# Selective scans dealt to stages by a table of counts, with softplus finished in the mamba stage

### What does this kernel compute?

```python
x = x + 0.5 * ffn(layernorm(x))
x = x + mamba(layernorm(x))
x = x + 0.5 * ffn(layernorm(x))

def ffn(x):                      # I = 1792, int4 weights times group scales
    return (silu(x @ Wg) * (x @ Wu)) @ Wd

def mamba(x):                    # D = 1024, N = 16 states, R = 32
    u, gate = split(x @ W_in.T)
    u = silu(causal_conv4(u) + conv_b)
    dt, B, C = split(u @ Wx.T)   # each through an rmsnorm
    delta = softplus(dt @ Wdt.T + dt_bias)
    # for every t:
    state = exp(delta_t * A) * state + (delta_t * u_t) * B_t
    y_t = sum_n state * C_t
    return ((y + u * D) * silu(gate)) @ W_out.T
```

### Which lines change?

Duos are numbered through all chunks. A table, PLAN, gives for every stage how many are done before its own work and in each tile, turn or gap. Every engine walks its own count. The softplus logarithm moves from the FFN into the mamba stage; VectorE adds it and makes delta*u in four pieces, either at the head of the next FFN or spread over its tiles. B/C rows are loaded by ScalarE's queue instead of SyncE's. The product with C is one instruction of 1024 elements instead of two of 512, and so is the saving of the carried states. GpSimd's layer norm steps work on both token tiles at once.

```diff
+PLAN = {
+    (1, 1): (0, [0, 1, 1, 1, 1, 1, 1, 1, 1, 1, 1, 1, 1, 1]),
+    ("m", 1): (1, [2, 2, 2, 1], [1, 0, 1]),
+    (1, 2): (1, [1, 1, 1, 1, 1, 1, 1, 1, 1, 1, 0, 1, 1, 1]),
+    ("g", 0): (1, [0, 1, 1, 1, 1, 1, 1, 0]),
+    ("m", 2): (1, [2, 2, 2, 1], [1, 0, 1]),
+    (2, 0): (2, [1, 1, 1, 1, 1, 1, 1, 1, 1, 1, 1, 1, 1, 1]),
+    ("g", 1): (1, [0, 1, 1, 1, 1, 1, 1, 0]),
+    (1, 3): (1, [1, 1, 1, 1, 1, 1, 1, 1, 1, 1, 1, 1, 1, 1]),
+    ("m", 3): (1, [1, 1, 1, 0], [0, 0, 0]),
+    (2, 1): (0, [0, 1, 1, 1, 1, 1, 1, 1, 1, 1, 1, 1, 1, 1]),
+    ("g", 2): (1, [0, 1, 1, 1, 1, 1, 1, 0]),
+    (2, 2): (1, [1, 1, 1, 1, 1, 1, 1, 0, 1, 1, 1, 1, 0, 0]),
+}
...
 # ScalarE
+            def load_bc():
+                m = loaded[0]
+                while m < NC * PASSES and m // PASSES < stored[0] and (m < 2 or decayed[0] > PER_PASS * (m - 1)):
+                    c, p = divmod(m, PASSES)
+                    if p == 0:
+                        act.wait_ge(bcst_s, 16 * (c + 1))
+                    if m >= 2:
+                        act.wait_ge(z_s, PER_PASS * (m - 1))
+                    for w in range(2):
+                        act.dma_start(bcr[:, m % 2, w, :, :], ...).then_inc(bc_s[m % 2], 16)
+                    loaded[0] = m = m + 1
...
             def mamba(c, nxt):
...
                 act.wait_ge(ab_s, DT * (c + 1))
                 nc.scalar.activation(y, y, ACT.Exp, scale=-1.0).then_inc(sp_s, 1)
+                duos(behind[2])
                 act.wait_ge(sp_s, 2 * c + 1)
                 nc.scalar.activation(y, y, ACT.Ln, bias=1.0).then_inc(sp_s, 1)
+                stored[0] += 1
+                load_bc()
...
 # VectorE
+            def times_c(d):
...
+                dve.wait_ge(scan_s, 2 * d + 2)
+                if d >= 2:
+                    dve.wait_ge(sum_s, d - 1)
+                nc.vector.tensor_tensor(zbuf[:, h, :, :, :].rearrange("p n s t -> p s n t"), st[:, :, :, :],
+                                        bcr[:, p % 2, 1, QN * h:QN * h + QN, :].unsqueeze(1).to_broadcast([P, 2, QN, T]),
+                                        ALU.mult).then_inc(z_s, 1)
...
 # VectorE, FFN behind a mamba stage
+                if OPENS.get((layer, c)) == "head":
+                    for jj in range(TURNS):
+                        add_log(TAIL[layer, c], jj)
+                    for jj in range(2):
+                        delta_u(TAIL[layer, c], jj)
...
+                    for n in range(IT):
+                        half(n)
+                        if OPENS.get((layer, c)) == "head" and n == 0:
+                            for jj in range(2, TURNS):
+                                delta_u(TAIL[layer, c], jj)
+                        if OPENS.get((layer, c)) == "tiles" and n < TURNS:
+                            add_log(TAIL[layer, c], n)
+                        if OPENS.get((layer, c)) == "tiles" and 2 <= n < TURNS + 2:
+                            delta_u(TAIL[layer, c], n - 2)
...
 # VectorE, FFN tile
-                def half(it, s, pas, jj):
-                    a_part(it, s)
-                    scan(pas, jj, 2 * s)
-                    h_part(it, s)
-                    scan(pas, jj, 2 * s + 1)
-                    times_c(pas, jj, 2 * s)
-                    times_c(pas, jj, 2 * s + 1)
+                def half(n):
+                    parts(min(3 * tiles[n], 1))
+                    a_part(n // 2, n % 2)
+                    parts(min(3 * tiles[n], 1))
+                    h_part(n // 2, n % 2)
+                    parts(max(3 * tiles[n] - 2, 0))
```

More of the change, by code:

```diff
@@ L80 @@
[L80 to L90, removed]
@@ L92 @@
-CROSSED = [(c, PASSES - 1) for c in range(NC - 1)]
-EARLY = [n for n in PREPARED if n and n[0] == "g"]
+PER_PASS = 2 * TURNS
+PER_CHUNK = PASSES * PER_PASS
+DUOS = NC * PER_CHUNK
+STAGES = [(1, 0), ("m", 0), (1, 1), ("m", 1), (1, 2), ("g", 0), ("m", 2), (2, 0), ("g", 1), (1, 3), ("m", 3), (2, 1), ("g", 2), (2, 2), ("g", 3), (2, 3)]
+NEXT = {("m", 0): (1, 1), ("m", 1): (1, 2), (1, 2): ("g", 0), ("m", 2): (2, 0), (2, 0): ("g", 1), ("g", 1): (1, 3), ("m", 3): (2, 1), (2, 1): ("g", 2), (2, 2): ("g", 3)}
@@ new lines @@
+PREPARED = list(NEXT.values())
+EARLY = [n for n in PREPARED if n[0] == "g"]
+TAIL = {b: a[1] for a, b in zip(STAGES, STAGES[1:]) if a[0] == "m"}
+PLAN = {
[12 rows of a table added]
+}
+for stage in STAGES:
+    PLAN.setdefault(stage, (0, [0] * (TURNS if stage[0] == "m" else DT if stage[0] == "g" else IT)) + (([0, 0, 0],) if stage[0] == "m" else ()))
+STARTS = {}
+for stage in STAGES:
+    STARTS[stage] = sum(PLAN[b][0] + sum(sum(part) for part in PLAN[b][1:]) for b in STAGES[:STAGES.index(stage)])
+assert STARTS[STAGES[-2]] == DUOS
@@ new lines, with place @@
+OPENS = {stage: "head" if STARTS[stage] == PER_CHUNK * c else "tiles" for stage, c in TAIL.items()}
+for stage in STAGES:
+    if stage[0] == "g":
+        assert STARTS[stage] >= PER_CHUNK * (stage[1] + 1)
+    if OPENS.get(stage) == "tiles":
+        assert STARTS[stage] + PLAN[stage][0] + sum(PLAN[stage][1][:TURNS + 2]) <= PER_CHUNK * TAIL[stage]
+    if OPENS.get(stage) == "head":
+        assert PLAN[stage][0] == 0 and PLAN[stage][1][0] == 0
+def place(d):
+    c, q = divmod(d, PER_CHUNK)
+    p, q = divmod(q, PER_PASS)
+    return c, p, q // 2, q % 2
@@ L97, in behind @@
+def schedule(ffn, mamba, out):
+    for stage in STAGES:
+        if stage[0] == "m":
+            mamba(stage[1], NEXT.get(stage))
+        elif stage[0] == "g":
+            out(stage[1], NEXT.get(stage))
+        else:
+            ffn(stage[0], stage[1], NEXT.get(stage))
 def behind(stage):
@@ L124, in carried @@
 def carried(c):
-    return 4 * CHUNK_TURNS * sum(1 for b in range(c) if (b + 1) % PER_BATCH)
+    return PER_CHUNK * sum(1 for b in range(c) if (b + 1) % PER_BATCH)
 def first(*values):
@@ L292, in load_stream, with ffn @@
                     load_slices(behind[0], 0, STREAM)
[L294 to L308, removed]
+            def ffn(layer, c, nxt):
                 if layer == 2:
@@ L367, in weigh @@
[L367 to L371, removed]
+                m = STAGES.index(stage)
+                g.wait_ge(var_s, TT * (m + 1))
+                nc.gpsimd.tensor_tensor(rstd, var, neghalf[:, 0:TT], ALU.pow).then_inc(rstd_s, 1)
+                g.wait_ge(rstd_s, m + 1)
+                nc.gpsimd.tensor_tensor(shift, negmean, rstd, ALU.mult).then_inc(shift_s, 1)
@@ L390, in pass_start @@
[L390 to L444, removed]
+                                        ALU.mult).then_inc(w_s, 1)
@@ new lines, in weigh_up_to, with duos, open_chunk, ffn @@
+            def weigh_up_to(d):
+                while weighed[0] < min(d, PER_CHUNK * opened[0]):
+                    weigh()
+            def duos(n):
+                for _ in range(n):
+                    weigh_up_to(summed[0] + 3)
+                    add_up()
+            def open_chunk(stage, where):
+                if OPENS.get(stage) == where:
+                    opened[0] += 1
+                    weigh_up_to(summed[0] + 2)
+            def ffn(layer, c, nxt):
+                stage = layer, c
+                before, tiles = PLAN[stage]
+                if stage not in PREPARED:
+                    norm_rstd(stage)
+                if stage == STAGES[0]:
@@ L448, in ffn @@
                         up_low(i, 0)
-                prepare(nxt)
-                run_pass(passes[0])
-                run_pass(passes[1])
+                open_chunk(stage, "head")
+                duos(before)
+                for n in range(IT):
+                    duos(tiles[n])
+                    if n == 0 and nxt:
+                        norm_rstd(nxt)
+                    if n == TURNS + 1:
+                        open_chunk(stage, "tiles")
             def up_low(i, b):
@@ L457, in up_low, with mamba @@
                                         wu[:, 0, :, bass.ds(i * 256, 256)], ALU.subtract).then_inc(prep_lo[1], 1)
[L459 to L465, removed]
+            def mamba(c, nxt):
+                before, of_turn, behind = PLAN["m", c]
+                norm_rstd(("m", c))
+                duos(before)
+                for jj in range(TURNS):
+                    duos(of_turn[jj])
+                norm_rstd(nxt)
+                g.wait_ge(ms_s, 3 * (c + 1))
                 if c:
@@ L468, in mamba, with out @@
                 nc.gpsimd.tensor_tensor(rms[:], ms[:], neghalf[:, :].rearrange("p (a b) -> p a b", a=3), ALU.pow).then_inc(rms_s, 1)
-                finish(pas)
-            def out(c, pas, nxt):
+                for n in behind:
+                    duos(n)
+            def out(c, nxt):
+                before, tiles = PLAN["g", c]
                 if ("g", c) not in PREPARED:
                     norm_rstd(("g", c))
-                rest(("g", c))
-                run_pass(pas, True)
-                prepare(nxt)
+                duos(before)
+                for n in range(DT):
+                    duos(tiles[n])
+                    if n == 0 and nxt:
```

(98 more changed lines are left out.)

398 lines of the change are left out of this document (111 added, 287 removed).

### What does the profiler show before the change?

One profiled execution on the slowest core, in us unless ns is written; L12 is line 12 of the kernel. 1 busy time (PEld: TensorE's weight loads), 2 busy tenths in 40 slices (PEclk: granted clock), 3 DMA queues, 4 the chain that ended last, 5 costly groups with the idle time before them and its releaser, 6 DMA issues.

```text
span 1046.6 us, 14734 instructions
## 1 busy us (share of the span) xinstructions
PE 800.1 (76%) x4104; PEld 548.6 (52%) x4104; DVE 805.4 (77%) x1554; ACT 431.6 (41%) x1019; POOL 675.3 (65%) x466
## 2 busy tenths in 40 slices
PE   3897799653589876517996869957979757989798
PEld 2665676342456544415654536636646434656465
DVE  5762628979999897999998989948889999993212
ACT  4222644343564443537643444426844433431100
POOL 3210107947599989557999989961789988990000
PEclk9998789776599998856999979987889987999899
DMA  9982310120101033201012320002010430004000
GB/s 319 320 272 80 91 44 0 41 61 20 42 1 40 33 111 109 70 1 42 1 40 93 116 74 29 12 11 83 31 41 0 131 98 33 0 1 140 1 0 20
DMA packets 40854, 69.43 MB, mean 66 GB/s; under 512 B 4032, under 2 KB 18624, under 8 KB 40800
## 3 DMA queue, kind: packets, MB, share of 16 engines
q1 hardware_dynamic: 40800, 68.82, 20.6%
HBM read 66.58 MB, written 2.23 MB: 66 GB/s over the span
## 4 chain that ended last, share of the span: by engine, by line
POOL 36%; PE 16%; DVE 10%; issue 7%; ACT 6%; DVEq 0%; POOLq 0%; ACTq 0%
POOL scanbuf L372 15%; POOL scanbuf L381 10%; POOL y L388 10%; PE gu L1117 4%; DVE st L765 4%; PE acc L1131 3%; PE gu L1219 2%; PE acc L1188 2%; ACT dA L526 2%; PE acc L1225 2%; DVE hT_f L946 2%; PE gu L1090 1%; DVE scanbuf L780 1%; DVE u L953 1%; POOL ln L362 1%
## 5 line engine op out<-in xcount | busy, mean ns | idle before, releaser
L372 POOL TENSOR_TENSOR scanbuf<-u,scanbuf 128x1024 f32<-128x1024 f32 x128 | 302.8, 2366 | 43.2 <-DVE u L1013 43.2
L526 ACT ACTIVATE dA<-delta,a_sb 128x256 f32<-128x256 f32 x512 | 219.9, 472 | 119.4 <-DVE st L765 119.0
L1131 PE MATMUL acc<-wd,hT_f 128*128 (+1 forms) x448 | 224.8, 629 | 44.9 <-DVE hT_f L866 44.8
L381 POOL TENSOR_TENSOR scanbuf<-scanbuf 128x512 f32<-128x512 f32 x128 | 174.3, 1362 | 87.2 <-DVE scanbuf L780 87.1
L1117 PE MATMUL gu<-xT_f,wg 128*128 128x256 f16 x1344 | 180.7, 289 | 17.2 <-POOL wu L456 8.1
L765 DVE TENSOR_TENSOR_SCAN st<-dA,carry,scanbuf 128x256 f32<-128x256 f32 x256 | 177.2, 742 | 20.8 <-POOL scanbuf L372 14.6
L1117 PEld LDWEIGHTS gu<-xT_f,wg 128*128 (+1 forms) x1344 | 138.0, 103 | 97.5 <-issue 72.3
L765 DVE TENSOR_TENSOR_SCAN st<-dA,scanbuf 128x256 f32<-128x256 f32 x256 | 161.7, 681 | 26.9 <-POOL scanbuf L372 18.6
L1117 PE MATMUL gu<-xT_f,wu 128*128 128x256 f16 x1344 | 171.2, 279 | 0.0
L388 POOL TENSOR_TENSOR y<-y,scanbuf 128x512 f32<-128x512 f32 x128 | 162.8, 1272 | 11.1
L780 DVE TENSOR_TENSOR scanbuf<-st,scanbuf 128x512 f32<-128x512 f32 x256 | 168.9, 679 | 1.1
(11 more groups left out here) (80 smaller groups left out, 723.1 us busy)
## 6 DMA issues: line engine op xcount, KB each, us to landing
stream<-in_wstream SPq DMA_DIRECT2D x96, 256.0 KB, 2.6
scanbuf<-bc_scratch SPq DMA_DIRECT2D x32, 512.0 KB, 4.7
scanbuf<-in_gate_q SPq DMA_DIRECT2D x6, 512.0 KB, 5.4
scanbuf<-in_gate_s SPq DMA_DIRECT2D x6, 512.0 KB, 6.9
scanbuf<-in_up_q SPq DMA_DIRECT2D x6, 512.0 KB, 6.8
scanbuf<-in_up_s SPq DMA_DIRECT2D x6, 512.0 KB, 8.0
y<-in_down_q SPq DMA_DIRECT2D x12, 256.0 KB, 3.8
y<-in_down_s SPq DMA_DIRECT2D x12, 256.0 KB, 4.4
```

Of the source, the lines that this page charges most:

```text
L372: nc.gpsimd.tensor_tensor(wbuf[:, 2 * h:2 * h + 2, :, :], u2[:, c % 2, bass.ds(2 * jj, 2), :].unsqueeze(2).to_broadcast([P, 2, QN, T]), bc ...
L381: nc.gpsimd.tensor_tensor(zbuf[:, h, 0, :, :], zbuf[:, h, 0, :, :], zbuf[:, h, 1, :, :], ALU.add).then_inc(zz_s[h], 1)
L526: ins = nc.scalar.activation(dA[k % 2][:, i, :], tile(delta2[:, c % 2, :, :], j), ACT.Exp, scale=a_sb[:, p, bass.ds(j, 1), a:a + 1].rearra ...
L1131: ins = nc.tensor.matmul(acc[tt][:, :], hT[:, s, tt * P:(tt + 1) * P], tile(wd, it * 2 + s), start=starts, stop=ends)
```

### What were the times without the change?

| what | us |
|---|---|
| median of 3 runs | 1051.3 (1050.56 to 1051.88) |
| the profiled execution's own time | 1048.74 |
| its span | 1046.6 |
| VectorE (DVE) busy | 805.4 (77%) |
| TensorE (PE) busy | 800.1 (76%) |
| GpSimd (POOL) busy | 675.3 (65%) |
| ScalarE (ACT) busy | 431.6 (41%) |
| POOL in the chain that ended last | 36% of the span |

### What was predicted before the run?

The prediction took GpSimd as the bound where the change acts. Terms 22 + 8 - 8 + 3 - 6 gave about 19 us off, less 2 for doubt: 17, so 1034 us, between 1018 and 1048.

### Faster or slower?

Change in run time: +4.0%.

The changed kernel takes 1093.6 us (median of 4 runs, 1091.98 to 1094.88) where the kernel before takes 1051.5 us: ratio 1.0403, 95% interval 1.0389 to 1.0417. It is 42 us slower. The profiled execution took 1091.98 us, with a span of 1090.3 us.

A forecast was written before the change was run, and what follows sets the result against it.

The forecast's parts named there:

- GpSimd sets the pace, 5.0 us a duo: Where the change acts: each duo (scans of two channel tiles over two states) costs GpSimd 5.0 us; 128 follow one another.
- The first scanning FFN starts early, worth 22 us net: FFN (1,1): scans some 5 us after its start, not 24; five extra duos save 25 us, stage 3 us longer.
- Mamba stages: 5.1 us a duo: Two more duos in each of two mamba stages: neutral; four in the last stretch it 12 us, not 20: 8 won.
- The last scanning FFN shrinks by 12 us: Last scanning FFN, 16 duos to 12: TensorE's 68.6 of 82 us allow some 12 us less, not 20: 8 lost.
- 3 us less in the mamba stages from the longer product: C product of 1024 instead of two of 679 ns: 3 us less in mamba stages, nothing where GpSimd binds.
- The later opening of the other chunks and the transfers: Other chunks opening later and transfers issued by ScalarE: perhaps 6 us lost together, mostly in-order waits.
- The way to slower: Scans and products wait for each other, VectorE binds; 0.2 us more per duo costs 26 us: 1060 us; slower 0.11.

The follow-up runs named there:

- all four moves: Changed kernel with decays among the activations, Ln behind the second tanh, delta and delta*u joined, and one duo per mamba stage moved behind the normalizing: 1072.8 us, ratio 1.0210.

### Why was the prediction wrong?

The prediction said 1034 us, 17 us faster; measured were 1093.6 us, 42 us slower (ratio 1.0403). The main cause: the two FFN stages that follow the mamba stages of chunks 1 and 2 became 15.7 and 22.5 us longer, 38.2 of 43.7 us of span. Under the new code they are that long with the old counts of duos too (19.7 and 21.4 us longer, and 16.6 us in a third such stage; the whole kernel then took 1115.0 us). So it isn't the counts of duos that cost, but the new order of work where a mamba stage meets its FFN (the hand-over) and in that FFN's tiles. About half of the loss is shown to be two things in it: decays that ScalarE makes too late, and delta and delta*u cut into pieces on VectorE.

- **GpSimd sets the pace, 5.0 us a duo.** True in the first scanning FFN, where weighings follow one another every 4.9 us. Not in the two stages that decide: in the longer one VectorE is busy for 93.75 of 109.0 us and GpSimd for 83.7. It already was in the kernel before, for 81.71 of 86.45 us, beside GpSimd's 79.8. With two engines that near to the bound, work or waits added to either one can lengthen the stage; with 6.9 us of VectorE's work taken out of it, it became 6.4 us shorter. The prediction named VectorE only as the rival, and in the mamba stages.
- **The first scanning FFN starts early, worth 22 us net.** The start was right (first weighing at 141.5 us instead of 161.5). The stage took 13 duos for 8 at a price of 6.5 us, where 3 were forecast. What the five duos were worth further on was overrated: eleven duos taken from six later stages gave back 29.8 us, 2.7 each and not 5. In the second layer's FFN of chunk 1, three fewer duos shortened the stage by only 4.1 us, since it now stands still through Ln first: VectorE waits 13.5 us for it there.
- **Mamba stages: 5.1 us a duo.** The two with two more duos grew by 6.1 and 6.5 us, where 10 were counted, and this isn't the duos' price: with the old 8 duos under the new code they took 72.1 and 72.4 us, no less than with 10 (70.7 and 72.9). VectorE's operations of the convolution in them took 5.2 and 5.6 us more than before. The last mamba stage grew by 16.5 us with four duos, where 12 were counted; the same operations took 21.6 us there for 13.3.
- **The last scanning FFN shrinks by 12 us, because four duos leave it and TensorE then binds.** It shrank by 13.1 us, to 67.9 with TensorE busy for 64.9. The bound was right, the size in part luck: with all 16 duos under the new code the stage was already 8.0 us shorter.
- **3 us less in the mamba stages from the longer product.** They became longer, as told above.
- **The later opening of the other chunks and the transfers cost perhaps 6 us together.** This is the step that failed: a guess, with no row behind it, on just the part where the two stages grew by 38.2 us. It named waits in ScalarE's order, rightly, but far too small, and the four pieces of delta and delta*u on VectorE stood at nothing, while eight of them cost 7.3 us more in one stage than the two long instructions had. Reading the diff against ScalarE's queue would have shown the waits. Before, the decays for the next duos were issued between the 16 activations that empty PSUM; after, they stand behind all 16, behind exp, and in part behind Ln with a table load of 1.28 us on each side. The first scan behind the hand-over waited 11.45 us, the next 2.25 us.
- **The way to slower** was named as the chain of each scan behind the product before it, with VectorE as the bound. VectorE did become the busier engine, for other reasons. With the product split in two again the kernel took 1095.3 us (ratio 1.0438, the changed kernel's 1.0403): the length of the product isn't it. The chain itself, with one signal for both halves, wasn't taken apart.

How much of the loss comes back when something is taken away: with the decays put back among the activations the kernel took 1083.6 us, 10 us less, its VectorE work unchanged; with delta and delta*u joined to one instruction each it took 1084.1 us, 10 us less, VectorE's work in one stage down by 6.9 us; Ln put back between the tiles gave nothing alone (1094.8 us); the three together 1079.0 us, and with one duo moved behind the small normalizing operations 1072.8 us. That is about half of the 42 us (ratio 1.0210 for 1.0403); the two stages together give back 22 of their 38.2 us. Taking all duos out of the hand-over, with the other three moves, took 1079.4 us, no less than those three alone: part of the time moved to the out stages behind, which took 50.1 and 48.1 us.

Why four pieces cost more than one long instruction: alone, a piece of 512 elements takes 0.68 us; beside a working GpSimd it took 1.6 to 1.7 us on average in the longer of the two stages, while the long one of 2048 takes 2.28 us at best and 2.9 there. The delay comes per instruction, 0.9 to 1.0 us for a piece and 0.6 us for the long one. The six small normalizing operations show it too: 1.00 us with GpSimd idle, 4.15 us with GpSimd at work, for the same data. The Trainium skill, page "SBUF — State Buffer", section "Who interferes with whom", has a rule for it: GpSimd and VectorE share one pair of ports as an exclusive lock, and a VectorE instruction with two SBUF inputs contends with a GpSimd instruction that reads SBUF. From that rule one would expect each such instruction to be able to wait for one of GpSimd's, so that cutting work into pieces multiplies the waits. The traces agree: the FFN's operations, which read one input from PSUM, keep their 0.41 us beside the same GpSimd work.

Open: the other half. In the kernel with all four moves, those two FFN stages are still 7.6 and 8.7 us longer than before, the first scanning FFN and the three mamba stages with more duos 36 us, and the stages with fewer duos give back about 29. The traces point at the convolution: its operations on VectorE, with two SBUF inputs, took 80.6 us in the whole kernel before and 99.5 us after the change, and the four moves leave them so (32.1, 32.4 and 21.7 us in the three mamba stages). In the last mamba stage they ran without any GpSimd scan work before (0.48 us each) and beside it now (0.72 and 0.81 us), so the delay looks like that of the pieces; no run took it away, and whether it comes from the order of whole duos among the convolution's taps isn't shown. The single signal for both halves of a product wasn't tried. The transfers from ScalarE's queue weren't tried by themselves either; in the changed kernel 8.6 us of ScalarE's idle time ahead of the tiles' tanh ended with a product with C, for which only those transfers wait in its queue, where the kernel before has none.

### What carries over to other kernels?

Before moving work between stages, list for each queue what then stands in front of the operations that feed the busiest engine: a latency chain such as exp, table load, Ln, table load belongs behind the decays that keep the scans running, not in front. Price a stage by every engine within a tenth of its length, not by the slowest alone; here two were, and the second took over. And where VectorE works on SBUF operands beside a busy GpSimd, few long instructions are cheaper than many short ones.

### What did the runs show of the hardware?

- A VectorE operation of 16 or 32 elements with two SBUF inputs: six take 1.00 us with GpSimd idle, 4.15 us with GpSimd weighing. An addition of 512 elements takes 0.68 us or up to 1.97 us. In the kernel before, one such operation of 128 elements had already taken 2.38 us. The taps of the convolution, 256 elements, take 0.48 us each where GpSimd does no scan work and up to 0.98 us on average where it does.
- GpSimd pays as well: in the longer FFN stage its sums of 512 elements took 1.72 and 1.60 us beside pieces, where 1.26 is usual. Beside the long instructions of the kernel before, two of its sums took 3.32 us each, so a long instruction holds GpSimd up for longer; what the short ones cost is on VectorE's side.
- Changing from exp and tanh to Ln and back costs ScalarE two table loads of 1.28 us each, and the next activation starts at once behind the load. The Trainium skill, page "ScalarE: Activation LUTs", section "What ACT_TABLE_LOAD costs", gives about 1283 ns for the load, which the trace agrees with; it adds a drain of about 1380 ns, which no row here shows: decays end at 525.36 us, the load starts at 525.38 us and Ln at 526.67 us.
